# Two transformer blocks on 8 cores: block 1's self-attention taken by turns of two sequences, with a new timetable of the dense steps

## The diff under test

The groups of block 1's self-attention take another order: the first halves (eight heads) of both sequences of a pair, then both second halves. Before it was sequence 0 whole, then sequence 1 whole. The same 160 groups and the same dense steps are there. The timetable of the dense steps is another throughout, as are the slots whose transposed probabilities ScalarE copies (28 of 80 in place of 33; VectorE copies the others). The core of the diff:

```diff
@@ class Schedule, __init__
         for L, kind, s in self.ORDER:
-            self.first[L, kind, s] = len(self.groups)
+            by_turns = (L, kind) == (1, "self")
+            if by_turns and s % PAIR:
+                continue
+
+            seqs = range(s, s + PAIR) if by_turns else (s,)
             for p in range(PARTS[L]):
-                self.part_at[L, kind, s, p] = len(self.parts)
-                self.parts.append((L, kind, s, p))
-            self.groups += [(L, kind, s, g) for g in range(H // HEADS_OF[kind])]
+                for b in seqs:
+                    if p == 0:
+                        self.first[L, kind, b] = len(self.groups)
+                    self.part_at[L, kind, b, p] = len(self.parts)
+                    self.parts.append((L, kind, b, p))
+                    per_part = PART_HEADS[L] // HEADS_OF[kind]
+                    self.groups += [(L, kind, b, g) for g in range(p * per_part, (p + 1) * per_part)]
@@ TIMETABLE, the slots around groups 64 to 71 (the others differ in the same manner)
-   58: f1/0/a/2 f1/0/a/3 f2/0/0/0 f2/0/0/1 cs/0/3/0! st/1/0/0 f2/0/1/0 ws/1/0/6 ws/1/0/7 nm/1/0/0 f2/0/1/1 ck/0/3/0
-      st/1/1/0 qs/0/3/0
-   59: cv/0/3/0 nm/1/1/0 ck/0/3/1 t/1/a/0
-   60: q/1/a/0! k/1/a/0 cv/0/3/1 q/1/a/1!
-   62: k/1/a/1! q/1/a/2 k/1/a/2! v/1/0/0 k/1/a/3 v/1/0/1
-   63: q/1/a/3! bias/1/0/0 r2/0/2/0 v/1/1/0 v/1/1/1 r1/1/0/0
-   66: hot/0/1/0 cst/1/0/0 n2/0/2/0 b2/0/2/0
-   68: n1/1/0/0 o2/0/2/0 cnm/1/0/0
-   70: r1/1/0/1 r1/1/1/0 r1/1/1/1 n1/1/0/1 o1/1/0/0
-   72: n1/1/1/0 o1/1/0/1
+   58: f1/0/a/2 f1/0/a/3 f2/0/0/0 f2/0/0/1 cs/0/3/0! st/1/0/0 f2/0/1/0 ws/1/0/6 nm/1/0/0 f2/0/1/1 ws/1/0/7 st/1/1/0
+      ck/0/3/0 cv/0/3/0
+   59: nm/1/1/0 ck/0/3/1 qs/0/3/0 t/1/a/0
+   60: q/1/a/0! q/1/a/1! k/1/a/0!
+   62: cv/0/3/1 k/1/a/1! q/1/a/2 k/1/a/2!
+   63: r2/0/2/0 v/1/0/0 k/1/a/3 q/1/a/3!
+   65: r1/1/0/0 v/1/1/0 bias/1/1/0 v/1/0/1 cst/1/0/0 n2/0/2/0 hot/0/1/0 r1/1/1/0
+   66: v/1/1/1
+   67: b2/0/2/0
+   68: o2/0/2/0 n1/1/0/0!
+   70: cnm/1/0/0 n1/1/1/0
+   71: qs/0/3/1 o1/1/0/0
+   72: bias/1/0/0
+   73: r1/1/0/1 n1/1/0/1! o1/1/1/0 r1/1/1/1 ct/1/0/0
@@ ACT_COPIES
-    0 24 32 34 38 46 50 60 72 74 76 78 80 82 84 86 88 96 98 100 102 106 110 112 116 122 124 128 132 140 142 154
-    156
+    18 24 34 38 42 46 60 70 74 76 78 80 82 86 88 96 110 112 114 116 124 126 130 132 138 150 154 156
```

More of the change, by code:

```diff
@@ L132 @@
 TIMETABLE = """
[L133 to L143, removed]
@@ L144 @@
-   14: n1/0/2/0!
-   15: qs/0/0/1 cv/0/1/0 ck/0/1/0
-   17: b1/0/2/0 ck/0/1/1
-   18: n1/0/3/0!
[L148 to L156, removed]
+   -1: st/0/1/0 st/0/0/0 st/0/2/0 nm/0/1/0 silu mod0a nm/0/0/0 mod0at bias/0/1/0 foldb st/0/3/0 t/0/a/0 bias/0/2/0
+      foldv! foldbt r1/0/0/0 nm/0/3/0 nm/0/2/0 q/0/a/0 k/0/a/0 t/0/b/0
+    0: k/0/b/0
+    1: foldk
+    2: q/0/b/0 v/0/0/0
+    4: mod1 mod0b cs/0/0/0
+    6: n1/0/0/0 mod1t v/0/1/0
+    7: b1/0/0/0
+    8: mod0bt o1/0/0/0
+    9: bias/0/0/0 r1/0/1/0 st/0/0/1 ck/0/0/0 n1/0/1/0
@@ new lines @@
+   10: b1/0/1/0 nm/0/0/1
+   11: cv/0/0/0
+   12: o1/0/1/0 bias/0/3/0 v/0/3/0 r1/0/2/0 st/0/1/1 v/0/2/0 nm/0/1/1 t/0/a/1 cs/0/1/0! ck/0/0/1 cv/0/0/1 q2/0/a/0
+   14: qs/0/0/0 qs/0/0/1 n1/0/2/0
+   15: cv/0/1/0 bias/0/0/1 ck/0/1/0 b1/0/2/0
+   17: ck/0/1/1 r1/0/3/0 qs/0/1/0
+   18: n1/0/3/0!
+   21: o1/0/2/0
+   22: b1/0/3/0 st/0/2/1 ws/1/0/0!
+   24: o1/0/3/0 st/0/3/1 cv/0/1/1
+   25: ws/1/0/1 bias/0/2/1
+   27: nm/0/2/1 nm/0/3/1
+   28: t/0/b/1
+   29: r2/0/0/0
+   31: bias/0/3/1
+   32: cs/0/2/0
@@ L157 @@
+   33: q2/0/b/0
+   35: n2/0/0/0! qs/0/1/1
    37: ck/0/2/0
    39: b2/0/0/0
[L159 to L167, removed]
-   56: f1/0/a/0 f1/0/a/1
-   58: f1/0/a/2 f1/0/a/3 f2/0/0/0 f2/0/0/1 cs/0/3/0! st/1/0/0 f2/0/1/0 ws/1/0/6 ws/1/0/7 nm/1/0/0 f2/0/1/1 ck/0/3/0
-      st/1/1/0 qs/0/3/0
@@ L199 @@
-   98: k/1/b/0 cnm/1/1/0 k/1/b/1! ct/1/1/0 qs/1/1/0 k/1/b/2
-   99: q/1/b/0
-  100: q/1/b/1! ct/1/1/1 ks/1/0/7! q/1/b/2! v/1/3/0 q/1/b/3! v/1/2/0 n2/1/0/0 k/1/b/3 v/1/2/1
-  101: ck/1/1/0
[L203 to L254, removed]
+   40: o2/0/0/0
+   42: bias/0/1/1 qs/0/2/0 ws/1/0/2! ws/1/0/3
+   43: st/0/0/2
+   44: cv/0/2/0 r2/0/1/0
+   48: nm/0/0/2
+   50: n2/0/1/0!
+   51: b2/0/1/0
+   52: o2/0/1/0 qs/0/2/1 ws/1/0/4 st/0/1/2 bias/0/1/2 ws/1/0/5
+   53: cv/0/2/1
+   54: ck/0/2/1 hot/0/0/0 nm/0/1/2 bias/0/0/2 t/0/a/2
+   56: f1/0/a/0 f1/0/a/1
+   58: f1/0/a/2 f1/0/a/3 f2/0/0/0 f2/0/0/1 cs/0/3/0! st/1/0/0 f2/0/1/0 ws/1/0/6 nm/1/0/0 f2/0/1/1 ws/1/0/7 st/1/1/0
+      ck/0/3/0 cv/0/3/0
@@ new lines @@
+   59: nm/1/1/0 ck/0/3/1 qs/0/3/0 t/1/a/0
[10 more added lines that the diff above has]
+   73: r1/1/0/1 n1/1/0/1! o1/1/1/0 r1/1/1/1 ct/1/0/0
+   74: o1/1/0/1 st/1/0/1 n1/1/1/1! nm/1/0/1 ct/1/0/1
+   76: o1/1/1/1 st/1/1/1
@@ new lines @@
+   78: nm/1/1/1
+   79: ck/1/0/0! ck/1/0/1 t/1/a/1
+   81: ks/1/0/0 st/0/2/2 q2/1/a/0
+   83: ck/1/0/2! q2/1/a/1
+   85: ks/1/0/1 qs/1/0/0 cv/1/0/0
+   86: ks/1/0/2! ck/1/0/3! cv/1/0/1
+   88: cst/1/1/0
+   89: q2/1/a/2 r2/0/3/0 qs/1/0/1
+   90: ck/1/0/4 cv/1/0/2 ks/1/0/3 nm/0/2/2
+   91: n2/0/3/0! ck/1/0/5! qs/1/0/2 b2/0/3/0 cv/1/0/3
+   92: cv/1/0/4 o2/0/3/0 st/0/3/2 ks/1/0/4! bias/0/2/2
+   93: nm/0/3/2 q2/1/a/3
+   94: ck/1/0/6!
+   95: t/0/b/2 ks/1/0/5
+   96: f1/0/b/0 cnm/1/1/0 f1/0/b/1 f1/0/b/2 qs/1/0/3! bias/0/3/2 f1/0/b/3 r2/1/0/0 f2/0/2/0 f2/0/2/1 st/1/2/0
+      f2/0/3/0 nm/1/2/0 f2/0/3/1 ck/1/0/7 st/1/3/0 nm/1/3/0 cv/1/0/5 ks/1/0/6! hot/0/4/0 t/1/b/0
@@ new lines @@
+   98: k/1/b/0! k/1/b/1 ct/1/1/0 k/1/b/2 q/1/b/0
+  100: q/1/b/1! q/1/b/2! v/1/3/0 ks/1/0/7! bias/1/3/0 ct/1/1/1! q/1/b/3! r2/1/0/1 v/1/2/0 n2/1/0/0! bias/1/0/1
+  101: ck/1/1/0
+  104: k/1/b/3! v/1/3/1 cv/1/1/0
+  106: ck/1/1/1 n2/1/0/1 ks/1/1/0 qs/1/1/0 v/1/2/1 cst/1/2/0 r1/1/2/0
+  108: bias/1/1/1
+  109: bias/1/2/0 o2/1/0/0 n1/1/2/0! r1/1/3/0 ck/1/1/2 r1/1/2/1
+  110: cv/1/1/1 n1/1/3/0! ks/1/1/1!
+  111: r1/1/3/1 ks/1/1/2 ck/1/1/3
+  112: n1/1/2/1! o1/1/2/0 qs/1/1/1 ck/1/1/4! ks/1/1/3
+  114: cnm/1/2/0 ck/1/1/5! o1/1/3/0 n1/1/3/1! ks/1/1/4!
@@ new lines @@
+  116: o1/1/2/1 st/1/2/1 nm/1/2/1 cv/1/1/2 cv/1/1/3 o1/1/3/1 qs/1/1/2! ks/1/1/5! cv/1/1/4 st/1/3/1
+  118: nm/1/3/1 ck/1/1/6
+  119: cv/1/1/5 qs/1/1/3 ck/1/1/7! t/1/b/1 ct/1/2/0
+  120: ks/1/1/6 q2/1/b/0
+  121: ct/1/2/1 o2/1/0/1
+  123: ks/1/1/7
+  124: r2/1/1/0 qs/1/2/0! ck/1/2/0 n2/1/1/0 bias/1/3/1 q2/1/b/1 ck/1/2/1 ks/1/2/0
+  125: q2/1/b/2 o2/1/1/0 ck/1/2/2! cv/1/2/0 ks/1/2/1
+  127: r2/1/1/1 st/1/0/2 ck/1/2/3 cv/1/2/1 cst/1/3/0 qs/1/2/1 cv/1/2/2
+  129: nm/1/0/2 q2/1/b/3
+  130: ks/1/2/2! n2/1/1/1 ck/1/2/4 cv/1/2/3 ks/1/2/3
@@ new lines @@
+  132: o2/1/1/1 qs/1/2/2 st/1/1/2 bias/1/1/2 ks/1/2/4
+  133: ck/1/2/5 cv/1/2/4 nm/1/1/2
+  135: ck/1/2/6 cnm/1/3/0 t/1/a/2
+  136: cv/1/2/5 bias/1/2/1 ks/1/2/5! r2/1/2/0 ct/1/3/0! ck/1/2/7! f1/1/a/0 f1/1/a/1
+  137: bias/1/0/2 ct/1/3/1 ks/1/2/6
+  138: f2/1/0/0 ck/1/3/0! ks/1/2/7! qs/1/2/3
+  139: f1/1/a/2 ck/1/3/1! n2/1/2/0 ks/1/3/0
+  140: f2/1/1/0 ks/1/3/1!
+  141: ck/1/3/2 cv/1/3/0
+  142: qs/1/3/0!
+  143: cv/1/3/1 ck/1/3/3! ks/1/3/2
+  144: ck/1/3/4 qs/1/3/1 f1/1/a/3 cv/1/3/2
+  145: r2/1/2/1 o2/1/2/0 ks/1/3/3! ck/1/3/5! f2/1/1/1 qs/1/3/2 n2/1/2/1
@@ L255 @@
+  147: ks/1/3/4 ks/1/3/5
+  148: ck/1/3/6 ck/1/3/7 cv/1/3/3
+  149: o2/1/2/1
+  150: st/1/2/2
+  151: qs/1/3/3
+  152: r2/1/3/0 bias/1/2/2 ks/1/3/6! nm/1/2/2 cv/1/3/4
+  153: ks/1/3/7 cv/1/3/5 n2/1/3/0
+  156: r2/1/3/1 t/1/c/2 f2/1/0/1
+  159: o2/1/3/0
+  160: n2/1/3/1!
+  166: f1/1/c/0 o2/1/3/1 st/1/3/2
+  172: f1/1/c/1 nm/1/3/2 f2/1/2/0
+  178: t/1/d/2 f2/1/2/1 f1/1/d/0 f1/1/d/1 f2/1/3/0
+  184: f2/1/3/1 bias/1/3/2
 """
 ACT_COPIES = """
-    0 24 32 34 38 46 50 60 72 74 76 78 80 82 84 86 88 96 98 100 102 106 110 112 116 122 124 128 132 140 142 154
```

## What the kernel has to compute

```python
def block0(x, c, text):              # 16 heads of 16
    sh1, sc1, shx, scx, sh2, sc2 = split(silu(c) @ W_ada + b_ada, 6)
    q, k, v = split((ln(x) * (1 + sc1) + sh1) @ W_qkv + b_qkv, 3)
    x = x + attend(q, k, v) @ W_proj + b_proj
    ctx = text @ W_ctx + b_ctx
    x = x + attend((ln(x) * (1 + scx) + shx) @ W_q, ctx @ W_k, ctx @ W_v) @ W_out + b_out
    return x + gelu_tanh((ln(x) * (1 + sc2) + sh2) @ W_fc1 + b_fc1) @ W_fc2 + b_fc2

def block1(x, c, context):           # 16 heads of 64, rotary embedding on q and k
    x = x + attend(rope(a1 @ wq), rope(a1 @ wk), a1 @ wv) @ wo + bo      # a1 = adaln(x, c)
    cn = ln(context) * lnc_w + lnc_b
    x = x + attend(rope(a2 @ cwq), rope(cn @ cwk), cn @ cwv) @ cwo + cbo # a2 = adaln(x, c) of the new x
    return x + gelu(adaln2(x, c) @ w1 + b1) @ w2 + b2

def attend(q, k, v):                 # for each head
    return softmax(q @ k.T * d ** -0.5) @ v
```

## Where the time went without the edit

| | us |
|---|---|
| median of 3 runs | 431.25 (430.26 to 477.68) |
| the profiled execution | 432.07 |
| span of its slowest core (core 6) | 430.3 |
| spans of the 8 cores | 426.1 to 430.3 |

### Its profile

The page is one execution under the profiler, slowest core; times in us unless marked ns, Lnnn a source line. Parts: engine busy times, 40 slices in busy tenths (PEclk is TensorE's granted clock), DMA queues, the critical chain, the costliest instruction groups (busy, mean ns, idle before and its releaser), DMA issues.

```text
span 430.3 us, 11100 instructions; the slowest of 8 cores (426.1 to 430.3 us)
## 1 busy us (share of the span) xinstructions
PE 395.9 (92%) x4041; PEld 325.6 (76%) x4041; DVE 302.4 (70%) x716; ACT 287.1 (67%) x908; POOL 204.8 (48%) x238
## 2 busy tenths in 40 slices
PE   0988898898899989999999999999999999999997
PEld 0676686667777848778888877888888788888786
DVE  3457758766725656789893797688899988688621
ACT  1299886886785447678874755984855679666542
POOL 3203163445415792148853299465359746364110
PEclk9999999998999996999999999999999999999999
DMA  7992029821100300010000510000010000000000
GB/s 179 271 310 81 2 51 274 296 61 50 48 4 1 133 0 3 2 35 4 0 2 2 204 37 2 2 2 2 2 36 3 2 0 2 2 2 2 2 21 19
DMA packets 12298, 23.15 MB, mean 54 GB/s; under 512 B 4480, under 2 KB 8944, under 8 KB 10836
## 3 DMA queue, kind: packets, MB, share of 16 engines
q1 hardware_dynamic: 11680, 22.02, 17.3%
q10 hardware_dynamic: 564, 0.41, 0.4%
HBM read 22.02 MB, written 0.41 MB: 52 GB/s over the span
## 4 chain that ended last, share of the span: by engine, by line
PE 62%; DVE 15%; ACT 10%; issue 5%; POOL 4%; DMA 2%; SPq 1%; DVEq 0%; POOLq 0%; ACTq 0%
PE dense L1323 37%; PE attention L1529 11%; DVE arena L1104 5%; PE features_out L1595 5%; ACT arena L1059 5%; PE attention L1546 4%; DVE arena L1112 3%; DVE arena L1182 2%; POOL arena L820 2%; DMA arena<-in_w_k 2%; POOL arena L821 2%; PE dense L1460 1%; DVE arena L1225 1%; PE dense L1398 1%; ACT arena L966 1%
## 5 line engine op out<-in xcount | busy, mean ns | idle before, releaser
L1323 PE MATMUL dense<-arena 128*128 128x200 f32 (+4 forms) x752 | 161.1, 365 | 4.2 <-ACT arena L892 0.8
L1323 PEld LDWEIGHTS dense<-arena 128*128 128x128 f32 (+1 forms) x752 | 121.2, 181 | 27.8 <-issue 7.0
L1059 ACT ACTIVATE arena<-attention,arena 128x361 f32<-128x361 f32 (+1 forms) x256 | 113.0, 462 | 36.5 <-DVE arena L1104 35.7
L1104 DVE TENSOR_REDUCE arena<-attention 128x1 f32<-128x361 f32 (+1 forms) x160 | 78.8, 533 | 32.1 <-PE attention L1529 31.0
L820 POOL TENSOR_TENSOR arena<-arena 128x361 f32<-128x361 f32 (+1 forms) x56 | 59.7, 1066 | 55.6 <-DVE arena L1184 53.1
L821 POOL TENSOR_TENSOR arena<-arena 128x361 f32<-128x361 f32 (+1 forms) x56 | 61.5, 1098 | 4.4
L1529 PE MATMUL attention<-kc,q_split 64*128 64x362 f32 x384 | 49.5, 363 | 6.3 <-DVE arena L1112 4.1
L1059 ACT ACTIVATION_READ_ACCUMULATOR arena<-attention,arena 128x1 f32 (+1 forms) x256 | 54.4, 212 | 0.0
L1182 DVE TENSOR_TENSOR arena<-arena 128x361 f32<-128x361 f32 (+1 forms) x56 | 42.9, 767 | 13.5 <-ACT arena L892 11.7
L808 POOL TENSOR_TENSOR arena<-arena 100x1 f32<-100x1 f32 (+1 forms) x28 | 17.3, 618 | 66.2 <-DVE arena L1136 58.7
L1529 PEld LDWEIGHTS attention<-kc,q_split 64*128 64x128 f32 x384 | 30.0, 187 | 19.5 <-DVE arena L1112 9.3
(11 more groups left out here) (93 smaller groups left out, 524.7 us busy)
## 6 DMA issues: line engine op xcount, KB each, us to landing
arena<-in_w_f SPq DMA_DIRECT2D x4, 1024.0 KB, 11.1
arena<-in_wmod SPq DMA_DIRECT2D x1, 1024.0 KB, 8.1
arena<-in_wada SPq DMA_DIRECT2D x1, 1024.0 KB, 11.6
arena<-in_w_q SPq DMA_DIRECT2D x1, 1024.0 KB, 7.7
arena<-in_w_k SPq DMA_DIRECT2D x1, 1024.0 KB, 10.8
arena<-in_w_v SPq DMA_DIRECT2D x1, 1024.0 KB, 13.9
arena<-in_w_o SPq DMA_DIRECT2D x1, 1024.0 KB, 16.1
arena<-in_w_co SPq DMA_DIRECT2D x1, 1024.0 KB, 12.7
```

Of the source, the lines that this page charges most:

```text
L1059: ins = nc.scalar.activation(prob[0:rows_, n % PROBS, k * keys:(k + 1) * keys], score_of(n)[0:rows_, k * keys:(k + 1) * keys], ACT.Exp, bi ...
L1104: nc.vector.tensor_reduce(negmax[0:rows_, n % ATTENTION_BANKS, 0:heads], score_of(n)[0:rows_, 0:heads * keys].rearrange("p (h k) -> p h k" ...
L1323: mm = nc.tensor.matmul(out_, stationary, moving, start=(n == 0), stop=(n == len(pairs) - 1))
```

## Forecast, written ahead of the run

The prediction took TensorE to bound the kernel, busy 395.86 us of the 430.3 us span. Its terms summed as 431.25 - 2.2 - 1.7 + 0.7 = 428.0 us, with a range of 421.0 to 434.0.

## On the chip

New time over old: 0.9937, so faster.

The changed kernel takes 429.27 us (median of 10 runs, 427.5 to 476.69) against 431.37 us (10 runs, 430.26 to 477.68): the ratio is 0.9937, with a 95% interval of 0.9918 to 0.9956. So it is about half a per cent faster, 2 to 3 us. The highest values are executions in which a whole die ran at a lower clock; the ratios leave such executions out.

A forecast was written before the change was run, and what follows sets the result against it.

The forecast's parts named there:

- The kernel is bound by TensorE: Whole run: TensorE is busy 395.86 of 430.3 us; reordering can win only some of the other 24 us and lost clock.
- The 2.2 us wait for the last rotation goes: Block 1's self-attention, groups 66 and 67: scores no longer wait for GpSimd's last rotary column groups, winning 2.2 us.
- The clock gives back 1.7 us: The 20 us after the rotations, granted clock 0.83: full clock returns up to 3.4 us, half of it counted, 1.7 us.
- Other waits are reshuffled and 0.7 us is lost there: Whole run: score waits for probability copies (4.1 us) and small ones shift with new slots and fewer ScalarE copies, losing 0.7 us.
- The strongest way to the other side: Early dense steps idle TensorE 3 us, low clock costs 3.4, the 2.2 us wait returns at group 68: 437.7 us.

## Afterwards

### Why the prediction was right

The main cause of the gain: TensorE no longer stands idle for 2 us in front of the second pair of score groups of block 1's self-attention, and no longer runs at half clock for 3 to 7 us behind that wait. It takes two things together: the order by turns, so that these scores no longer need the last rotary column groups from GpSimd, and value projections moved into that gap. With these two alone the kernel took 0.9944 of the time of before; the order alone took 0.9969, the projections alone 1.0010, all the new slots without the order 1.0113, and the whole change 0.9937 and 0.9956.

- The kernel is bound by TensorE, so that only some of its idle time and lost clock can be won. This held: busy time on the slowest core is 394.0 us against 395.9, and the time moved by half a per cent. The wait for the first weights stayed, 10.6 us against 10.7.
- The 2.2 us wait for the last rotation goes, because the second pair of groups becomes the other sequence's first half. The wait for GpSimd went, but this step failed in holding that its 2.2 us would be won by the order. With the order alone TensorE stood in the same place for a VectorE copy (1.51 us), for exponentials (0.52 us) and once more behind (0.22 us). A wait is put down to what ended last, and the next to last had ended only 0.6 us earlier. Between groups 64 and 72 (the self-attention of the first two sequences) nearly the same work took 15.8 us with the order alone and 16.4 to 16.7 us in the old order, both at full clock, so the order alone won 0.6 to 0.9 us of waiting. The whole change has 0.84 us of idle time there, since its new slots put 3.68 us of projections in between, on which the prediction had not counted.
- The clock gives back 1.7 us. The half-speed stretch at 160 us is gone from all eight profiled cores, as forecast, but the term was too large: by the estimate below about 0.7 us. With the wait of the old kernel filled by idle products, 60 of 72 cores kept the full clock, and those took 426.0 us on average; the kernel before took 427.4 over all cores, so its low clock cost 1.4 us. The traces of the stretch between groups 64 and 72 agree: 17.9 us before against 16.6 us with the wait filled, 1.3 us. The changed kernel lost 0.7 us (in its two comparisons the mean of all cores is 425.0 and 425.1, of those at full clock 424.4 and 424.3), since 42 of its 136 cores were still below full clock. In its two profiled executions these stretches lie near 42 or 101 us; the old kernel had one near 103 us too. At full clock the old kernel would also have shown 0.8 us more idle time (3.0 us against 2.19, in the kernel with only the projections moved): half speed had hidden part of the waits. By this estimate waits gave 1.65 us and the clock 0.7. It has a weak side: the 42 cores on which the kernel before itself kept its clock, none of them traced, took 425.2 us, not 426.0, and by them the waits gave 0.85 us and the clock 1.5. Which is nearer is not settled; the sum of 2.3 us is the same.
- Other waits are reshuffled and 0.7 us is lost there. No run measures this term by itself. By the first estimate 2.15 us less idle time in the gap (3.0 to 0.84 at full clock) became 1.65 us of span, so 0.5 us went elsewhere; by the second it would be 1.3 us.
- The strongest way to the other side, dense steps that leave TensorE idle a further 3 us early in the run and bring another low clock, with 437.7 us, did not happen. The new slots without the order came to nearly that time, 437.16 us, by another way: TensorE came to the scores 4 us earlier and waited 4.9 us for rotations, in front of groups 66 and 106. That rival also priced a stretch of 3.4 us at half clock at 3.4 us, which is all of it and not the half that is lost (the sixteen score matmuls took 1.66 us in place of 0.95).

The sum forecast 428.0 us, 3.25 us less than before, and 2.1 us less was measured between the medians (2.7 us by the ratio): 429.27 us, inside the range. Part of that is luck. Of the 1.5 us that the prediction counted for waits (2.2 less 0.7), the order alone gave about half, and the projections in the gap, for which it had no term, gave the rest. And the range of 421.0 to 434.0 us would have held an unchanged kernel at 431.4 us as well, so that the time alone confirms little of the mechanism; the runs with one part of the change at a time do.

On the clock, the Trainium skill, "TensorE: Matmul & The Clock Gate", section "What's actually happening", says that "the default state is throttled, and activity releases the throttle". The traces agree in part: in the old kernel sixteen score matmuls took 0.95 us before the idle wait and 1.66 us right behind it, and with idle products in the wait 0.95 us. But with the projections moved and the wait as long they took 0.95 us behind it as well, on seven of eight cores. The same section of the Trainium skill says that the number of matmuls at the low clock at a kernel's start differs from run to run of one kernel. Here the half clock in the middle of the run differs likewise: the unchanged kernel kept its full clock on 42 of 288 cores.

### What to carry to other kernels

Before a wait is counted as won, look for what ended next to last: taking away the last producer wins only the time up to the one before it, here 0.6 us of 2.2, and independent work has to be put into the gap for the rest. An order of the work and the slots around it belong together and are measured together: the order alone won 0.3%, all the new slots alone lost 1.1%, and the order with only two projections moved won as much as the whole change. Where a short idle wait is followed by a low clock, count the clock over many executions and cores, and not from one trace.

### What the runs showed of the hardware that was not expected

A wait of 2.2 us in a row of otherwise dense work was followed by a stretch of 3.4 or 6.8 us at half clock, on all eight cores of the profiled execution. With 3.68 us of projections moved from further ahead to just in front of the wait, and the wait as long as before, one core of eight had that stretch, and over the executions 32 of 88 cores kept the full clock, where 42 of 288 had. Why the work in front matters is not shown.

Half clock cost less than its share between groups 64 and 72. The eight cores of the kernel before lost 2.8 us of clock there on average (half of their 3.4 or 6.8 us), and took 1.3 us longer than with the wait filled. In part the slower work only stood where TensorE would have waited: it idled there for 2.19 us, and for 3.0 us in the kernel with the projections moved, nearly always at full clock. Over the whole run this is not settled: the kernel before lost 0.55% of its clock, 2.4 us of 427.4, which cost 1.4 us by the filled kernel and 2.2 us by its own cores at full clock.
